# First attention: gram products and sums of squares on all 128 rows and columns of the array

**Profile.** One profiled execution on the slowest core, in us unless ns is written; L12 is line 12 of the kernel. 1 busy time (PEld: TensorE's weight loads), 2 busy tenths in 40 slices (PEclk: granted clock), 3 DMA queues, 4 the chain that ended last, 5 costly groups with the idle time before them and its releaser, 6 DMA issues.

```text
span 1284.9 us, 19043 instructions
## 1 busy us (share of the span) xinstructions
PE 1207.0 (94%) x7508; PEld 749.8 (58%) x7508; DVE 795.8 (62%) x1543; ACT 495.9 (39%) x723; POOL 486.0 (38%) x282
## 2 busy tenths in 40 slices
PE   6799898998999999999999999999997999999898
PEld 5344344435555666556665566655665676767677
DVE  5344555667686656755567555676316878778584
ACT  2344544343444333443333433344314434343211
POOL 3220817131854444444444545445602333222100
PEclk9575878669999999999999999999999899999899
DMA  5010101000000000000000000002000000000000
GB/s 133 1 42 1 42 1 44 9 0 1 1 1 1 1 1 1 1 21 1 1 1 1 4 19 1 1 1 77 7 24 10 13 11 1 1 1 1 1 11 31
DMA packets 17718, 16.68 MB, mean 13 GB/s; under 512 B 4427, under 2 KB 15071, under 8 KB 17631
## 3 DMA queue, kind: packets, MB, share of 16 engines
q1 hardware_dynamic: 15200, 13.84, 3.9%
q10 hardware_dynamic: 2431, 1.63, 0.5%
HBM read 14.15 MB, written 1.31 MB: 12 GB/s over the span
## 4 chain that ended last, share of the span: by engine, by line
PE 83%; DVE 10%; issue 4%; ACT 2%; DMA 0%; POOL 0%; SPq 0%; POOLq 0%; DVEq 0%; ACTq 0%
PE scores L1875 10%; PE scores L1835 8%; PE scores L1513 6%; PE scores L1471 5%; PE scores L1817 4%; PE scores L2055 4%; PE scores L1908 3%; PE scores L1839 3%; PE scores L1900 3%; PE scores L1472 3%; PE scores L1473 3%; PE scores L1474 3%; PE scores L2133 3%; PE scores L2121 3%; PE scores L1886 3%
## 5 line engine op out<-in xcount | busy, mean ns | idle before, releaser
L1239 DVE TENSOR_REDUCE nmax<-scores 128x2 f32<-128x1024 f32 x160 | 195.2, 1220 | 55.7 <-PE scores L1817 55.5
L812 ACT ACTIVATE prob<-scores 128x1024 f32<-128x1024 f32 x108 | 105.6, 1026 | 168.9 <-PE scores L1839 168.9
L653 ACT ACTIVATE attnT<-scores 13x512 f32<-13x512 f32 (+2 forms) x142 | 83.7, 589 | 209.3 <-PE scores L1875 91.8
L601 POOL TENSOR_TENSOR ksum<-prob 128x1024 f32<-128x1024 f32 x27 | 64.9, 2403 | 244.0 <-PE scores L1886 198.1
L625 POOL TENSOR_TENSOR prob<-prob,inv 128x616 f32<-128x616 f32 x40 | 50.7, 1269 | 194.4 <-DVE inv L1388 194.4
L1875 PE MATMUL scores<-prob,vals 128*64 128x512 f32 x432 | 104.0, 601 | 0.0
L812 ACT ACTIVATE probT<-scores 128x1024 f32<-128x1024 f32 x52 | 50.9, 1026 | 83.5 <-PE scores L1839 83.5
L1817 PE MATMUL scores<-k_hi,q_hi 64*128 64x512 f32 x320 | 72.3, 446 | 2.2 <-DVE nmax L1239 1.2
L1835 PE MATMUL scores<-q_hi,k_hi 64*128 64x512 f32 x320 | 64.8, 398 | 7.2 <-issue 6.4
L1002 DVE TENSOR_TENSOR probT<-scores,prob 73x512 f32<-73x512 f32 x60 | 41.0, 683 | 48.3 <-PE scores L1513 36.4
L1839 PE MATMUL scores<-mrow,ones_r 64*128 64x512 f32 x320 | 64.8, 397 | 3.0 <-DVE mrow L1245 3.0
(11 more groups left out here) (321 smaller groups left out, 2738.5 us busy)
## 6 DMA issues: line engine op xcount, KB each, us to landing
resid<-x ACTq DMA_DIRECT2D x4, 320.0 KB, 7.3
w2v<-L_xattn_a_wv SPq DMA_DIRECT2D x1, 1280.0 KB, 6.7
w2k<-L_xattn_a_wk SPq DMA_DIRECT2D x1, 1280.0 KB, 5.4
out<-attnT SPq DMA_DIRECT2D x4, 320.0 KB, 2.5
wo<-L_xattn_a_wo SPq DMA_DIRECT2D x1, 800.0 KB, 4.9
w2o<-L_xattn_a_wo SPq DMA_DIRECT2D x1, 800.0 KB, 7.0
w_room<-L_xattn_a_wq SPq DMA_DIRECT2D x2, 320.0 KB, 3.1
w_room<-L_xattn_a_wq SPq DMA_DIRECT2D x8, 80.0 KB, 2.9
```

Source lines behind the costliest of these rows:

```text
L601: nc.gpsimd.tensor_tensor(total, a[:, 0:2 * BANK], a[:, 2 * BANK:4 * BANK], ALU.add)\
L653: nc.scalar.activation(out, in_, ACT.Copy, scale=scale).then_inc(done.up(), 1)
L812: nc.scalar.activation(ring[(2 * g + c // 2) % 3][:, half:half + 2 * BANK], two, ACT.Exp)\
L1239: nc.vector.tensor_reduce(nmax[:, g % 2, i, 0:D1 + 1:D1], scores[:, 0:2, :], X, ALU.max, negate=True)\
```

**Timings so far.**

- time, median of 3 runs: 1286.71 us (1286.1 to 1287.83)
- the profiled execution: 1286.62 us, span 1284.9 us
- TensorE busy: 1207.0 us, 94%
- VectorE, ScalarE, GpSimd busy: 795.8, 495.9, 486.0 us
- share of TensorE in the chain that ended last: 83%
- granted TensorE clock, mean: 0.935

**Reference program.**

```python
def first(x, ctx):                      # B=4, S=512, C=160, H=20
    text, ip = ctx[:, :-4], ctx[:, -4:]             # 73 and 4 tokens
    q = heads(x @ W_q)
    probs_t = softmax(q @ heads(text @ W_k).T * 8 ** -0.5)     # (b, h, 512, 73)
    text_out = probs_t @ heads(text @ W_v)
    qsem = l2norm(probs_t @ text)                   # 256 wide, only its norm and ip product matter
    sem = qsem @ l2norm(ip).T
    probs_ip = softmax(q @ heads(ip @ W_k_ip).T * 8 ** -0.5 + 0.5 * sem) * mask
    return (text_out + probs_ip @ heads(ip @ W_v_ip)) @ W_out + b_out + x

def second(x, ctx):                     # 20 heads of 64
    x = x + self_attention(layernorm(x))            # 512 keys
    x = x + cross_attention(layernorm(x), ctx)      # 77 keys
    return x + geglu_ff(layernorm(x))
```

**Change tried.** The product of a head reads all 128 rows of the weight tile and of the exponentials and writes all 128 rows of its bank; the sum of squares reads all 128 rows of its operands. What was not read before must hold zeros: columns 109 to 127 of the weight tiles, and rows 73 to 127 of the weight tiles, the exponentials and the products. GpSimd clears rows 64 to 127 of these buffers once at the start (the last two, which other data used before, after the key projections), and ScalarE waits for this before the first exponential. The number of products and of columns streamed (512) is the same.

```diff
--- before.py
+++ after.py
@@ -252,6 +252,7 @@
         rep_ready = sem("rep_ready")
         lane_cols = sem("lane_cols")
         const_ready = sem("const_ready")
+        rows_filled = sem("rows_filled")
         ctx_tr = sig("ctx_tr")
         ctx_ready = sig("ctx_ready")
         x_tr = sig("x_tr")
@@ -410,6 +411,7 @@
 
         POOL_CONSTS = 16
         POOL_FILLS = 10
+        ROWS_FILLED = 6
         KEY_BANKS = (7, 4, 5, 7, 4)
 
         @block.sync
@@ -516,9 +518,25 @@
             pool.memset(flat_at[:, 0:2 * BANK], 0.0).then_inc(const_ready, 1)
             pool.memset(nmx, 0.0).then_inc(const_ready, 1)
             for i in range(2):
-                pool.memset(gx[i][:, :, NTX:XC], 0.0).then_inc(const_ready, 1)
+                pool.memset(gx[i][:, :, NTX:], 0.0).then_inc(const_ready, 1)
+                pool.wait_ge(const_ready, POOL_FILLS - 3 + 2 * i)
                 pool.memset(gx[i][:, :, XC + D0:XC + D0 + 1], 1.0).then_inc(const_ready, 1)
             pool.wait_ge(const_ready, POOL_FILLS)
+            for i in (4, 5):
+                pool.memset(gp6[i][P // 2:, :], 0.0).then_inc(rows_filled, 1)
+
+            for i in range(2):
+                pool.memset(gx[i][P // 2:, :, 0:NTX], 0.0).then_inc(rows_filled, 1)
+            pool.wait_ge(const_ready, POOL_FILLS)
+
+            def zero_rows():
+
+                pool.wait_ge(krep_mm.handle, NG)
+                pool.wait_ge(w0_split, 1)
+                pool.wait_ge(lane_cols, 1)
+                pool.memset(flat_prob[P // 2:, :], 0.0).then_inc(rows_filled, 1)
+                pool.memset(flatT[P // 2:, :], 0.0).then_inc(rows_filled, 1)
+                pool.wait_ge(rows_filled, ROWS_FILLED)
 
             def split_leading(w, room, lo, n):
                 main, tail = room
@@ -574,6 +592,7 @@
                 nc.gpsimd.tensor_tensor(rstd[:, :], var_eps[:, :], minus_half[:, 0:RT], ALU.pow)\
                     .then_inc(rstd_ready.up(), 1)
 
+            zero_rows()
             pool.wait_ge(cleared, 2)
             for b in range(-1, B):
                 if element(b + 1):
@@ -657,6 +676,8 @@
                     return
                 R = NG * b + j
                 act.wait_ge(s0_mm.handle, 2 * R + half + 1)
+                if R == 0:
+                    act.wait_ge(rows_filled, ROWS_FILLED)
                 if half == 0 and R >= 2:
                     act.wait_ge(gp_ready.handle, GH * (R - 1))
                     act.wait_ge(ext_evac.handle, GH * (R - 1))
@@ -1510,19 +1531,21 @@
                 if n >= 2:
                     need_at(gp_ready, n - 1)
                     need_at(ext_evac, n - 1)
-                mm(bank[4 + n % 2][0:XC + XN, :], gx_of(b)[0:NTX, u, 0:XC + XN], e0[R % 2][0:NTX, u % GH, :],
+                mm(bank[4 + n % 2], gx_of(b)[:, u, :], e0[R % 2][:, u % GH, :],
                    start=True, stop=True).then_inc(gram_mm.up(), 1)
 
             def sem_squares(b, j):
                 R = NG * b + j
                 need_at(gp_ready, GH * (R + 1))
+                if R == 0:
+                    pe.wait_ge(rows_filled, ROWS_FILLED)
                 if j == 0 and b:
                     need_at(n2_evac, b)
                 if j == 0 and element(b + 1):
                     need_at(x_done, 2 * b + 4)
                 for r in range(GH):
-                    last = mm(bank[6][lane[r], :], one_col[0:NTX, D1 - 1 - j:D1 - 1 - j + LANE],
-                              gp(GH * R + r)[0:NTX, :], start=(j == 0), stop=(j == NG - 1))
+                    last = mm(bank[6][lane[r], :], one_col[:, D1 - 1 - j:D1 - 1 - j + LANE],
+                              gp(GH * R + r), start=(j == 0), stop=(j == NG - 1))
                 last.then_inc(n2_mm.up(), 1)
 
             def turn_extra(b, j, one):
```

**Forecast.** TensorE was taken to bound the first attention, with 142 of 244 us at 1.2 GHz; about 95 us rising at 0.38 each gave 36 us less, so 1251 us, between 1236 and 1273 us 8 times in 10.

**After the run.** The edit saved 2.7% of the run time.

The kernel takes 1252.08 us (median of 4 runs, 1250.46 to 1252.92) against 1287.03 us before on the same chip: a ratio of 0.9727, 95% interval 0.971 to 0.9744, 35 us less. The prediction was 1251 us.

The account below looks back on a forecast made before the run.

Parts of the forecast that it names:

- the answer to a partly used array: In the first attention, the 73 x 109 product was read as causing the low clock; zero-filled rows and columns would raise it.
- Idle time of TensorE: In the first attention, TensorE was said not to be idle when slow: around 115 us always busy at 0.50.
- How much of the slow time rises: In the first attention, about 95 of 142 us at 1.2 GHz rise; narrow score products and idle gaps stay.
- How much a risen microsecond is worth: In the first attention, a low stretch shrinks by 38% of its length rather than by half.
- Why TensorE waits at the full clock: In the first attention, TensorE is busy 4.39 of 5 us because the two banks wait for VectorE and ScalarE.
- The price of the clears: At the opening, GpSimd's late clears take about 6 us, done near 33 us, before the first exponential at 45.13 us.
- The way to the other side: Clock follows streamed products or toggling data; zeros change nothing, clears and wait delay the opening: 1290 us; slower 0.05.

**Why the prediction was right, and where its terms were off.**

**The main cause.** The first attention ran on a slow TensorE clock though TensorE was almost always busy, because its main products used only 73 of the 128 rows of the array; with all rows in use, 55 of them zeros, the clock is at its high level for most of the stretch (mean granted clock 0.92 instead of 0.71 while the heads are worked through). With 128 rows and the old 109 columns the kernel took 1252.55 us at a granted clock of 0.93 in the heads; with 128 columns and the old 73 rows it took 1286.69 us at 0.71; with the clears and waits alone 1286.55 us at 0.73. With the heads' products on 128 rows and columns and the sums of squares still on 73 rows it took 1256.32 us. The kernel before took 1287.65 us beside them.

**The low clock was read as the answer to a partly used array: right for the rows, wrong for the columns.** The prediction spoke of rows and columns together. The columns bring nothing that could be measured (ratio 0.9997, interval 0.9982 to 1.0012). A gain in proportion to the used area is excluded. Whether the number of rows counts, or a used area of which 73 x 128 (57%) is too little and 128 x 109 (85%) enough, can't be told from these runs.

**Idle time of TensorE didn't keep the clock low.** Between 110 and 125 us the kernel before was busy for 5.00 of every 5 us in the windows read, at a clock of 0.50. The Trainium skill, "TensorE: Matmul & The Clock Gate", Part 1, says that a hardware monitor sets the clock by how busy the engine has been recently, with 1.2 GHz as the state when idle. The trace agrees for the fall: it comes after waits of TensorE, which was busy for 1.86 of 4.00 us before one of the falls of the kernel after and for 0.99 of 3.00 us before one of the kernel before. For the return it doesn't agree: 5.00 of 5 us busy didn't bring the clock back before, and the same number of matmuls with more rows did.

**How much of the slow time rises: forecast 95 us, measured 109 us.** The mean clock gives an estimate of 142 us at 1.2 GHz in 244 us before, and of 33 us in 209 us after. The clock still falls where TensorE waits, as was said, and as often as before (six low stretches against five), but it comes back sooner: it fell near 89 us and was back from about 95 us, where it used to stay down until about 126 us.

**How much a risen microsecond is worth: forecast 0.38, measured 0.32.** That is 35 us of 109. TensorE's busy time fell by 46.8 us, 0.43 us for each risen one, where a head's product alone, from 1.92 to 1.02 us, gives 0.47. Another 11.8 us, 0.11 for each risen one, were lost to new waits. The two misses have opposite signs, 95 x 0.38 = 36 and 109 x 0.32 = 35, so it is by luck that the total of 1251 us came so close to the measured 1252.08 us.

**Why TensorE waits at the full clock: wrong.** The forecast said that it is busy for only 4.39 of 5 us because the two banks of the heads wait for VectorE and ScalarE to empty them. The trace of the kernel before puts the missing 0.61 us ahead of a product for the next element's queries, which waits for VectorE; the head's product behind it doesn't wait. In the kernel after, the heads' products wait for 1.9 us of the 29.3 us in which TensorE is idle. The largest part of the 11.8 us of new waits is 6.0 us ahead of the narrow score products of the next element, which wait for VectorE to empty their banks and did not wait before. The size was near, the reason was another.

**The price of the clears: right.** The late ones were put at 6 us, done near 33 us, with the first exponential at 45.13 us. They took 3.51 and 1.80 us and ended at 32.4 us, and the first exponential started at 44.88 us.

**The way to the other side**, in which zeros change nothing and the kernel takes 1290 us, fell with the main result. In this kernel 55 rows of zeros in the operands raised the clock.

**What to carry to other kernels.**

Where the granted clock of a stretch is low while TensorE is busy all the time, look at the rows (the contraction size) of its products. If they are well below 128 and the number of streamed columns is fixed, it is worth trying rows of zeros up to 128: from 73 rows they cost hardly any TensorE time at a given clock here (a head's product took 1.13 us instead of 1.11 at the high one) and raised the clock, and columns of zeros did not. The number of rows of a product doesn't decide alone. The second layer runs at a granted clock of 1.00 with products of 64 rows, but issues them in pairs on the two halves of the rows (two take 0.42 us together, and 0.40 us each). The gain is less than the ratio of the clocks, as VectorE, for which the next element's products wait, doesn't speed up: here each slow microsecond that rose gave back 0.32. Clear the rows once, in idle time of another engine and in buffers whose added rows nothing writes later.

**What was not expected of the hardware.**

- From 110 to 125 us TensorE was busy all the time at half clock. The mean clock was 0.71 over 244 us with the engine busy for 226 us, and 55 rows of zeros made it 0.92. Zeros were enough, but only once the instructions read them: cleared buffers alone left the time at 1286.55 us.
- Small differences between executions of one kernel go with the clock as well. Among the 19 runs of the kernel before, the fastest (1282.82 us) has a mean granted clock of 0.939 and the slowest (1291.93 us) 0.927.
- Not tried, so open: a number of rows between 73 and 128, the sum of squares on 128 rows with the product left narrow, and the added rows filled with something other than zeros.
